# Saving the expert weights earlier and in another order, with two split pieces moved ahead of the routing matmuls

**Profile.** One profiled execution on the slowest core, in us unless ns is written; L12 is line 12 of the kernel. 1 busy time (PEld: TensorE's weight loads), 2 busy tenths in 40 slices (PEclk: granted clock), 3 DMA queues, 4 the chain that ended last, 5 costly groups with the idle time before them and its releaser, 6 DMA issues.

```text
span 822.2 us, 14078 instructions
## 1 busy us (share of the span) xinstructions
PE 760.3 (92%) x4204; PEld 422.0 (51%) x4205; DVE 610.2 (74%) x1037; ACT 357.8 (44%) x621; POOL 227.8 (28%) x226
## 2 busy tenths in 40 slices
PE   8699999999997997998999999999926999999997
PEld 5346665565653443444444444445514666666663
DVE  6988766666654869999989998896876555555557
ACT  5855443434324445555544654443251333333331
POOL 3214444454421011001220111102102444444431
PEclk9889999999997997998999999999977999999999
DMA  9976659885736402700542211265474573333798
GB/s 317 376 277 222 220 206 312 318 321 166 241 131 157 111 1 58 147 1 13 102 66 26 65 15 14 64 234 139 174 272 144 184 270 115 115 116 113 233 316 307
DMA packets 44955, 137.27 MB, mean 167 GB/s; under 512 B 5488, under 2 KB 5488, under 8 KB 41584
## 3 DMA queue, kind: packets, MB, share of 16 engines
q1 hardware_dynamic: 27536, 86.38, 29.5%
q0 software_dynamic: 17376, 50.34, 22.4%
HBM read 85.32 MB, written 51.38 MB: 166 GB/s over the span
## 4 chain that ended last, share of the span: by engine, by line
PE 79%; DVE 12%; ACT 3%; issue 2%; DMA 2%; POOL 1%; SPq 0%; DVEq 0%; ACTq 0%; POOLq 0%
PE bank L664 63%; PE bank L658 5%; PE bank L779 3%; PE bank L947 2%; PE bank L863 1%; PE bank L704 1%; DMA space<-xn_rows,slot_src 1%; DVE space L1731 1%; DMA space<-x_in 1%; DVE space L1728 1%; DVE space L1435 1%; DVE bst L1429 1%; PE bank L881 1%; POOL rstd L617 1%; DVE space L1501 1%
## 5 line engine op out<-in xcount | busy, mean ns | idle before, releaser
L664 PE MATMUL bank<-space 128*128 (+2 forms) x2742 | 568.3, 359 | 7.1 <-ACT space L1203 2.1
L664 PEld LDWEIGHTS bank<-space 128*128 128x128 f16 (+1 forms) x2742 | 267.5, 98 | 251.6 <-issue 21.8
L589 POOL DMA_INDIRECT y_rows<-space,slot_dst x78 | 86.9, 1114 | 158.2 <-DVE space L1571 158.2
L585 POOL DMA_INDIRECT space<-xn_rows,slot_src x78 | 77.7, 997 | 109.1 <-PE bank L658 51.7
L1571 DVE TENSOR_SCALAR space<-bank,slot_gate 128x512 f32<-128x512 f32 x78 | 58.5, 751 | 58.2 <-PE bank L664 58.2
L1125 ACT ACTIVATE space<-bank 128x512 f16<-128x512 f32 x76 | 45.3, 597 | 127.3 <-PE bank L658 127.3
L1558 DVE SCALAR_TENSOR_TENSOR space<-bank,space 128x352 f32<-128x352 f32 x78 | 40.8, 523 | 54.7 <-PE bank L664 51.8
L1142 ACT ACTIVATE space<-bank 128x384 f16<-128x384 f32 x78 | 38.3, 490 | 88.6 <-PE bank L779 88.6
L1552 DVE TENSOR_TENSOR space<-bank,space 128x512 f16<-128x512 f32 x76 | 52.5, 691 | 25.3 <-ACT space L1125 25.2
L1728 DVE SCALAR_TENSOR_TENSOR space<-space,cang 128x512 f32<-128x512 f32 x84 | 63.0, 751 | 5.4 <-ACT space L1224 3.2
L658 PE MATMUL bank<-ident,space 128*128 128x128 f32 x432 | 64.8, 280 | 2.0 <-ACT space L1110 1.2
(11 more groups left out here) (210 smaller groups left out, 766.8 us busy)
## 6 DMA issues: line engine op xcount, KB each, us to landing
space<-ffn_w SPq DMA_DIRECT2D x8, 1472.0 KB, 8.7
w_saved<-space SPq DMA_DIRECT2D x8, 1472.0 KB, 8.4
space<-w_saved SPq DMA_DIRECT2D x8, 1472.0 KB, 9.1
xn_rows<-space SPq DMA_DIRECT2D x8, 1024.0 KB, 5.5
space<-y_rows SPq DMA_DIRECT2D x16, 512.0 KB, 5.8
space<-x_in SPq DMA_DIRECT2D x7, 1024.0 KB, 7.8
space<-att_w SPq DMA_DIRECT2D x12, 518.0 KB, 4.2
space<-y_rows POOLq DMA_DIRECT2D x6, 1024.0 KB, 9.3
```

The costliest lines, as they stand in the source:

```text
L585: gp.indirect_dma_start(dst, None, rows, bass.IndirectOffsetOnAxis(ap=index, axis=0)).then_inc(done, 16)
L589: gp.indirect_dma_start(y_rows, bass.IndirectOffsetOnAxis(ap=slot_dst[:, t:t + 1], axis=0), yo[:, t % 2], None).then_inc(y_st[t % 2], 16)
L664: last = pe.matmul(dst, a, b, start=(n == 0), stop=(n == len(terms) - 1))
```

**Starting point.**

| what | value |
|---|---|
| median of three runs | 824.08 us (824.03 to 825.82) |
| the profiled execution | 824.03 us, span 822.2 us |
| TensorE (PE) busy | 760.3 us, 92% |
| VectorE (DVE) busy | 610.2 us, 74% |
| ScalarE (ACT) busy | 357.8 us, 44% |
| GpSimd (POOL) busy | 227.8 us, 28% |
| chain that ended last, by engine | PE 79%, DVE 12%, ACT 3%, issue 2%, DMA 2% |
| stretch 112.3 to 122.1 us (one loop turn, with a save) | PE busy 9.54 of 9.80 us, DMA share 0.86 |
| stretch 190.6 to 200.4 us (one loop turn, no save) | PE busy 9.70 of 9.80 us, DMA share 0.53 |

**Reference program.**

```python
x = x + 0.5 * ffn(layernorm(x)); x = x + attn(layernorm(x)); x = x + 0.5 * ffn(layernorm(x))

def ffn(xf):                                       # E, TOP_K, D, H = 8, 2, 512, 352
    scores = xf @ gate_w.T + gate_b + bias
    top_scores, top_idx = top_k(scores, 2)
    gates = softmax(top_scores)
    comb = sum(one_hot(top_idx, 8) * gates[..., None], axis=1)
    h = silu(einsum('td,ehd->teh', xf, w1) + b1)
    y = einsum('teh,edh->ted', h, w2) + b2
    return einsum('ted,te->td', y, comb)
# attn: q, k, v projections, causal depthwise convolutions, a rotated and decayed state
# scanned over the tokens, RMS norm, silu gate, output projection (6 heads of 128)
```

**Change tried.** The save of expert j moves. Experts 0 to 3 are saved as soon as slot tiles 3 to 6 have been transposed, ahead of the first attention piece; experts 4 to 7 are saved in the first four turns, and in a turn the save is now issued ahead of the load of the piece. TensorE makes the ninth and tenth low-part piece between the two halves of the routing's token matmuls instead of behind both. ScalarE makes the high part of expert 4 in one instruction ahead of the first tile instead of in two halves, one of them behind the first tile's copies; VectorE's wait values follow.

```diff
--- before.py
+++ after.py
@@ -66,6 +66,7 @@
 CUTS = [(at, min(CH, FW - at)) for at in range(0, FW, CH)]
 HALVES = ((0, 3 * CH), (3 * CH, FW))
 LATER = OWN + BYPE
+SOON = 4
 LOW_BANKS = (6, 7, 0, 1)
 FIRST_BANKS = {2: 5, 3: 3}
 BY_PE = (2, 5, 8, 11, 14)
@@ -394,19 +395,26 @@
 
             def slot_weights():
 
+                def save(j):
+                    sp.dma_start(w_saved[bass.ds(j, 1), :, :].rearrange("a p w -> p (a w)"),
+                                 wexp[:, bass.ds(j, 1), :].rearrange("p a w -> p (a w)")).then_inc(w_save, 16)
+
                 def turn(j, keep=False):
                     sp.wait_ge(a_lo, j + 1)
+                    if keep:
+                        save(j + SOON)
                     sp.dma_start(apiece, att_w[bass.ds(j, 1), :, :].rearrange("a p w -> p (a w)")).then_inc(a_in, 16)
-                    if keep:
-                        sp.dma_start(w_saved[bass.ds(j, 1), :, :].rearrange("a p w -> p (a w)"),
-                                     wexp[:, bass.ds(j, 1), :].rearrange("p a w -> p (a w)")).then_inc(w_save, 16)
-
+
+                sp.wait_ge(w_ready, OWN)
+                sp.wait_ge(w_low, len(CUTS) * BYPE)
+                for j in range(SOON):
+                    sp.wait_ge(m_xt, 6 + j)
+                    save(j)
                 sp.wait_ge(s_slotg, 1)
                 sp.wait_ge(w_ready, E - BYPE)
-                sp.wait_ge(w_low, len(CUTS) * BYPE)
-                with sp.Fori(0, E) as j:
+                with sp.Fori(0, E - SOON) as j:
                     turn(j, True)
-                with sp.Fori(E, PIECES) as j:
+                with sp.Fori(E - SOON, PIECES) as j:
                     turn(j)
 
             def tiles_landed(k, n):
@@ -715,6 +723,9 @@
                     for n in range(AHEAD):
                         low_piece(OWN + n // len(CUTS), n % len(CUTS))
                 for k in (0, 1):
+                    if k and not ph:
+                        for n in range(AHEAD, AHEAD + 2):
+                            low_piece(OWN + n // len(CUTS), n % len(CUTS))
                     pe.wait_ge(s_ohs, 2 * ph + k + 1)
                     for t in range(NT):
                         last = pe.matmul(bank[5][:, 0:SLOT_TILES], OHlo[ph][:, k, t, :], OHtok[ph][:, k, t, 0:SLOT_TILES],
@@ -787,7 +798,7 @@
                               for a, part in ((hh, 0), (hh, 1), (hl, 0))]).then_inc(m_y, 1)
 
                 if not ph:
-                    for n in range(AHEAD, BYPE * len(CUTS)):
+                    for n in range(AHEAD + 2, BYPE * len(CUTS)):
                         low_piece(OWN + n // len(CUTS), n % len(CUTS))
                 pe.wait_ge(s_route, ph + 1)
                 slot_gates(ph, 0)
@@ -1151,8 +1162,6 @@
                     silu(t + 1, 1 - par)
 
                 first_x_high()
-                if not ph:
-                    half_high(LATER, 1)
                 silu(0, 0)
                 x_high(1, 1)
                 for t in range(2 * PEELED):
@@ -1406,7 +1415,7 @@
             for e in range(OWN, LATER):
                 for i in range(len(CUTS)):
                     low_piece(e, i)
-            half_high(LATER, 0)
+            split_high(LATER)
             slots(0)
             attention()
             attention_end()
@@ -1437,7 +1446,7 @@
 
             def low_cut(e, i):
                 at, w = CUTS[i]
-                v.wait_ge(w_hi, BYPE + 2 * (e - LATER) + (1 if at < HALVES[0][1] else 2))
+                v.wait_ge(w_hi, BYPE + 1 + (0 if e == LATER else 2 * (e - LATER) - (1 if at < HALVES[1][0] else 0)))
                 last = v.scalar_tensor_tensor(wexp[:, e, FW + at:FW + at + w], wstage[:, e % STAGES, at:at + w], WSCALE,
                                               wexp[:, e, at:at + w], ALU.mult, ALU.subtract)
                 if i == len(CUTS) - 1:
```

**Effect.** Slower: a run takes 1.2% more time than it did.

The changed kernel takes 834.5 us (832.21 to 835.7, 4 runs) beside 824.56 us for the kernel before: ratio 1.0115, 95% interval 1.0094 to 1.0137, so it is 9.9 us slower. Its profiled execution took 834.6 us, with a span of 832.8 us.

A forecast was written before the change was run, and what follows sets the result against it. The prediction took TensorE to bound the kernel (760 of 822 us busy). It summed 824.1 + 2.1 (head) + 5 (loop) + 0.4 (early saves) = 831.6 and predicted 831.0 us, range 824.2 to 835.5.

The forecast's parts named there:

- the direction: Whole kernel: slower by over 0.3% at chance 0.70, within 0.3% 0.18, faster by over 0.3% 0.12.
- the loop: Turns with attention pieces: piece behind the save lands 2.0 us past ScalarE's turn; TensorE loses 1.6 us in three turns, +5 us.
- the early saves: Four saves sent early compete with the gathers of tiles 3 to 7: +0 to 2 us, put at 0.4.
- the head: Start of first expert phase: two pieces between token matmul halves make indices, gather and transposes 2.1 us later; ScalarE gains nothing.
- nothing is won by ending the saves sooner: Saves of the experts: they were not on the chain, so ending them sooner gains nothing.

The follow-up runs named there:

- the head alone: Kernel before with pieces nine and ten between the token matmuls and expert 4's high part in one instruction, saves as before: 826.85 us, ratio 1.0032.

**Why the direction and the loop were right, and the early saves wrong.**

How late a slot tile is, here and below, is how much later its transposes start on TensorE than in the profile of the kernel before. Tiles are counted from 0.

**Main cause.** The change is 9.9 us slower (834.5 against 824.6 us), mostly because the moved saves crowd the DMA engines and the SyncE queue: with the moved saves alone the kernel took 831.0 us, 6.6 more than the kernel before. They do it in two ways of about 4 us each, late gathers behind the early saves and late attention pieces behind the saves in the loop, and about 1 us is won back. The rest is the head of the phase: alone it made 826.85 us, +2.4, and taken out of the changed kernel it gave 3.5 back.

**Right: the save ahead of the load.** The prediction said that the attention piece, now behind a 1472 KB save in the same queue, would land some 8.4 us after issue and cost three turns 1.6 us each, 5 us. It landed after 7.9 us, ScalarE waited 1.2 to 1.6 us in three turns, the tiles fell 4.1 us back, and with the load put ahead again, and nothing else, the changed kernel took 830.6 us, 3.9 less. The Trainium skill, "DMA: Bandwidth & Descriptors", section "Queues, rings and completion order", says that on each DMA engine descriptors are consumed in ring order, which the trace agrees with (7.9 us behind a save; ahead of it, in the kernel before, 4.2).

**Right in one step, with a cost left out: the head.** The prediction had 2.1 us from two pieces of 1.07 us between the token matmuls. From the start of the token matmuls to the first transposes it is now 8.4 us instead of 6.3 to 6.5, so that step held. It also said that the pieces taken off behind cost nothing, as TensorE waits there anyway. But with them gone TensorE idled 1.70, 0.59 and 1.33 us, the granted clock was 0.50 (1.2 GHz) at 61 to 65 us, and the first product took 3.70 us instead of 2.03; the product took 3.31 to 3.70 us in all four profiles with the changed head and 1.96 to 2.03 us in all four with the old one. These two make 3.7 us, and the head cost 2.4 to 3.5: part was offset by token matmuls that started earlier, 0.9 us in the profiles of the two kernels, as fewer of the low-part pieces ahead of them ran at 1.2 GHz. Whether the change brought that about is not shown, and the moved pieces and ScalarE's undivided high part were not tried apart. That 2.1 lay so near the 2.4 of the head alone is luck. The Trainium skill, "TensorE: Matmul & The Clock Gate", section "What's actually happening", says that the throttled clock is the default and activity releases it; the trace agrees, with 1.00 in this stretch where the pieces still filled the time before it.

**Wrong: the early saves, put at +0.4 us.** This is the step that failed. The prediction allowed 0 to 2 us for four saves beside the gathers of tiles 3 to 7 and worked neither figure out. They cost 4.2 us between tiles 3 and 12: three gathers came 1.05, 0.45 and 1.05 us late, for tiles 5, 6 and 7. Two things are in this.

- 1.8 of the 4.2 us had come by tile 5. The first save is issued 1.4 us behind the last load of expert weights, which has the same size. With the old head and the load ahead of the save, a kernel with early saves after tiles 3, 5, 7 and 9 lost 1.9 us between tiles 3 and 5; with early saves after tiles 5, 7 and 9 alone it lost nothing there, and took 824.2 us, as the kernel before.
- The other 2.4 us came between tiles 5 and 12, and with the same saves issued every two tiles 0.4 us of it was left. A save of 1,507,328 bytes each 4.5 us, the length of a tile, is 335 GB/s, and gather and scatter of 262,144 bytes each add 116 (an estimate from sizes and times): 451 GB/s asked. The trace shows 415 to 426 GB/s there, with the engines' share at 0.99 to 1.02, and no stretch of 5 us between 76 and 97 us has more than 434 in any of the kernels. A loop turn of 9.80 us with one save had already a share of 0.86 in the kernel before; here there is one each 4.5 us.

The Trainium skill, "DMA: Bandwidth & Descriptors", section "Specifications", has 435 GB/s as the fabric's ceiling; the 5 us stretches stay just below it, though a shorter one of the kernel after, 2.2 us from 41.8 us, shows 453 with a share of 1.11.

Spacing alone won nothing in the end (834.48 us), as the fourth save then stood in front of the first attention piece, for which ScalarE waited 3.15 us.

**Wrong: nothing is won by ending the saves sooner.** In the kernel before, the seven turns with a save take 9.7 us on average and those without one 9.4; the turns that lost their save took 9.4 in the kernel after. Four such turns gave back about 0.9 to 1.2 us. The two windows of the profile before were both laid 9.80 us long and could not show it; start times of the transposes do. What in a turn takes the 0.3 us is open, and it need not be the save alone: in the changed kernel with the load put ahead again, three turns with a save took 9.31 to 9.66 us, 9.5 on average.

**The sum.** Predicted were 2.1 + 5 + 0.4 = +7.5, which makes 831.6 us; 831.0 was stated, without a reason for the 0.6. The tiles show 2.8 + 4.2 + 4.1 - 0.9, at tile 28 +10.1, and the measured difference is 9.9. So the point lay 3.5 us low. The early saves alone were 3.8 us short and the head 0.7; the loop was 0.9 too dear and 0.9 was won back that had been put at nothing, and these hid part of the miss. The rest is the 0.6 and the 0.5 us by which the kernel before itself measured higher than the 824.1 of the prediction. 834.5 lies in the range of 824.2 to 835.5, 1.0 below its end.

**What to carry to other kernels.**

Before a transfer is moved, add up the bytes per step that will then be in flight and compare them with the highest rate that the trace shows over a step; where the sum was above it here (451 GB/s asked, 426 delivered), gathers came late though the moved saves were off the path. Look also at what else is in flight when the first of them starts: one save beside one weight load cost 2 us. In one queue, issue first what somebody waits for: a swap of two lines was worth 3.9 us here. And idle time put on TensorE ahead of its main work may be paid twice, once as a wait and once as a slower clock (3.70 us for a product of 2.03).

**What the runs showed that had not been expected.**

- The granted clock fell to 0.50 in 61 to 65 us behind idle times of at most 1.70 us each, with TensorE busy 3.30 of 5 us from 53 to 58 and 1.51 of the next 3; where it was busy 4.78 of 5 us and 1.59 of 3, it stayed at 1.00.
- Spacing the early saves alone made no difference in the end (834.48 us): it took 2.0 us off the gathers and put 2.6 us on the first attention piece, which ScalarE waited for 3.15 us.
- The head is uncertain by itself. In four profiles of kernels with the same old head the first transposes start at 56.87, 57.68, 58.38 (the kernel before) and 59.21 us, before any save was moved, and the granted clock of the stretch from 40 to 58 us is 0.90, 0.87, 0.85 and 0.82 in this order. The first matmuls of a low-part piece take 1.9 us at the 1.2 GHz level instead of 1.0, and the number of such pieces differs from profile to profile. Distances between tiles of one kernel are therefore safer than the distance of its first tiles from the kernel before.
